# A two-layer conditioned block: the second layer's residual sums stay in PSUM for statistics and norm, ScalarE copies them to SBUF, and the steps get a new order

### Which function is being tuned?

```python
# first layer
nx = layer_norm(x, gamma, beta)
evidence = softmax((nx @ Wq) @ (bank @ Wk).T * H ** -0.5) @ (bank @ Wv)
combined = concatenate([nx, evidence, anchor])
routed = sum(expert_out * router_probs)
g = sigmoid(silu(combined @ gate_w1 + gate_b1) @ gate_w2 + gate_b2)
x = x + g * (routed @ out_w + out_b)
# second layer
x = x + gate_a * (self_attention(modulate(ln(x), shift_a, scale_a)) @ W_proj + b_proj)
x = x + cross_attention(ln(x), ln(context)) @ W_cproj + b_cproj
h = gelu(modulate(ln(x), shift_m, scale_m) @ W_mlp1 + b_mlp1)
x = x + gate_m * (h @ W_mlp2 + b_mlp2)
```

### Which lines change?

`delta` and `attn_proj_out` write the new residual sum into the PSUM bank that already holds the other addend, no longer into `res`. `stats` and `norm` of norms 4 to 10 read that bank. A new step `keep` on ScalarE waits for the statistics and copies the bank into `res`; `norm` waits for that copy, and the bank is free for another use once the norm is written. Later adds to `res` wait for the copy as well. All steps stand in a new order in START, ITEM, SIDE_WORK and END; of these lists a part is shown. The matmuls are the same.

```diff
+SUMS = {("gate2", 0): 4, ("gate2", 1): 5, **{("attn_proj", p): 6 + p for p in range(5)}}
...
     (6, 10): [("hat_out", 6)],
-    (6, 11): [("proj", 5)],
-    (6, 15): [("proj_out", 5)],
...
-    (14, 1): [("stats", 8)],
-    (14, 5): [("gate_rows", 2)],
-    (14, 11): [("gate_rows", 3)],
-    (14, 17): [("attn_t", 3)],
-    (14, 19): [("attn_t_out", 3)],
-    (14, 20): [("norm", 8)],
-    (15, 2): [("gate_rows_out", 2)],
-    (15, 8): [("attn_proj_out", 3)],
-    (15, 9): [("attn_proj", 3)],
-    (15, 13): [("stats", 9), ("hat_out", 8), ("hat", 8)],
-    (15, 15): [("mlp1", 0, 0)],
-    (15, 16): [("mlp1", 0, 1)],
-    (15, 18): [("norm", 9), ("hat", 9)],
-    (15, 20): [("mlp1", 0, 2), ("mlp1_out", 0, 0), ("hat_out", 9), ("mlp1_out", 0, 1), ("mlp1", 0, 3)]}
+    (13, 19): [("attn_proj_out", 2), ("keep", 8)],
+    (13, 20): [("stats", 8)],
+    (14, 19): [("attn_t_out", 3), ("gate_rows", 3), ("gate_rows_out", 3)],
+    (15, 2): [("attn_t", 3)],
+    (15, 4): [("norm", 8)],
+    (15, 6): [("attn_proj", 3)],
+    (15, 8): [("hat", 8)],
+    (15, 11): [("hat_out", 8)],
+    (15, 12): [("attn_proj_out", 3), ("stats", 9)],
+    (15, 16): [("mlp1", 0, 0)],
+    (15, 18): [("keep", 9), ("norm", 9), ("mlp1", 0, 1), ("mlp1", 0, 2), ("mlp1", 0, 3)],
+    (15, 19): [("mlp1_out", 0, 0)],
+    (15, 20): [("hat", 9), ("mlp1_out", 0, 1), ("mlp1_out", 0, 2)]}
...
         def read_by(kind, *which):
             if kind == "gate2":
-                return "delta", *which
+                return "norm", SUMS["gate2", which[0]]
+            if kind == "attn_proj":
+                return "norm", SUMS["attn_proj", which[0]]
...
-                o = claim(("gate2", g), "res_ready", res_turn["delta", g], ALL)
+                o = claim(("gate2", g), "hat_ready", norm_turn["stats", SUMS["gate2", g]], ALL)
...
-                o = claim(("attn_proj", p), "res_ready", res_turn["attn_proj_out", p], ALL)
+                o = claim(("attn_proj", p), "hat_ready", norm_turn["stats", SUMS["attn_proj", p]], ALL)
...
+            def tokens_of(n, j):
+                if n in sum_in:
+                    return tok(bank(sum_in[n]), j)
+                kind, b0, _ = NORMS[n]
+                return (ctx_tok if kind == "c" else res)[:, b0 + j, :]
...
             def stats_(n):
-                t = ctx_tok if kind == "c" else res
                 for j in range(nb):
-                    last = dve.bn_stats(bn[:, j, :], t[:, b0 + j, :])
+                    last = dve.bn_stats(bn[:, j, :], tokens_of(n, j))
...
             def norm_(n):
-                t = ctx_tok if kind == "c" else res
                 dve.wait_ge(S["rstd_made"], k)
+                if n in sum_in:
+                    dve.wait_ge(S["res_kept"], kept_turn["keep", n])
                 for j in range(nb):
-                    last = dve.tensor_scalar(hat[:, k % 2, j, :], t[:, b0 + j, :], moments[:, n, j, 0:1],
+                    last = dve.tensor_scalar(hat[:, k % 2, j, :], tokens_of(n, j), moments[:, n, j, 0:1],
                                              rstd[:, n, j:j + 1], ALU.subtract, ALU.mult)
...
             def add_to_res(key, b0, nb):
-                t = res[:, b0:b0 + nb, :]
-                dve.tensor_tensor(t, t, by_batch(bank(key))[:, 0:nb, :], ALU.add).then_inc(S["res_ready"], 1)
+                t, o = res[:, b0:b0 + nb, :], by_batch(bank(key))[:, 0:nb, :]
+                dve.tensor_tensor(o if key in SUMS else t, t, o, ALU.add).then_inc(S["res_ready"], 1)
 
             def delta_(g):
-                dve.tensor_tensor(t, t, o, ALU.add).then_inc(S["res_ready"], 1)
+                dve.tensor_tensor(o, t, o, ALU.add).then_inc(S["res_ready"], 1)
...
             def attn_proj_(p):
                 dve.wait_ge(S["attn_proj_made"], p + 1)
+                dve.wait_ge(S["res_kept"], kept_turn["keep", (4, 5, 6, 7, 7)[p]])
...
             def mlp2_(g):
                 dve.wait_ge(S["mlp2_made"], g + 1)
+                dve.wait_ge(S["res_kept"], kept_turn["keep", 8 + g])
...
+            def keep_(n):
+                key = sum_in[n]
+                _, b0, nb = NORMS[n]
+                act.wait_ge(S["moments_ready"], norm_turn["stats", n])
+                act.copy(res[:, b0:b0 + nb, :], by_batch(bank(key))[:, 0:nb, :]).then_inc(S["res_kept"], 1)
```

More of the change, by code:

```diff
@@ L51 @@
 OUTS = [(0, 0, HB), (0, HB, HB), (1, 0, HB), (1, HB, 2), (1, HB + 2, 2)]
+SUMS = {("gate2", 0): 4, ("gate2", 1): 5, **{("attn_proj", p): 6 + p for p in range(5)}}
 MLPS = [(0, HB, 8), (HB, 2, 9), (HB + 2, 2, 10)]
 START = [
-    ("hat_out", 0), ("warm", 6), ("warm", 4), ("late_rows",), ("kq_w",), ("stats", 0), ("v0", 0), ("v0", 1),
-    ("kq_w_out",), ("kq", 0), ("hat", 0), ("kq", 1), ("norm", 0), ("stats", 1), ("late_rows_out",), ("w2_t", 0),
-    ("v0_out", 0), ("row_cols",), ("kq_out", 0), ("w2_t_out", 0), ("s0", 0), ("norm", 1), ("kq_out", 1),
@@ L62 @@
[L62 to L81, removed]
+    ("stats", 0), ("v0_out", 0), ("warm", 6), ("warm", 4), ("late_rows",), ("kq_w",), ("late_rows_out",),
@@ new lines @@
+    ("v0", 0), ("kq_w_out",), ("norm", 0), ("hat_out", 0), ("stats", 1), ("kq_out", 0), ("kq_out", 1), ("norm", 1),
+    ("s0_out", 0), ("kq", 0), ("v0_out", 1), ("row_cols_out",), ("p0", 0), ("w2_t_out", 0), ("hat_out", 1),
+    ("p0_t_out", 0), ("anchor_out",), ("hat", 0), ("kq", 1), ("rows_out",), ("v0", 1), ("split", 0), ("s0", 0),
+    ("begin", 0, 0), ("row_cols",), ("hat", 1), ("w2_t", 0), ("s0_out", 1), ("ev_out", 0), ("hidden_out", 0, 0),
+    ("w2_out_out", 0), ("begin", 0, 1), ("router_out", 0), ("hidden_out", 0, 1), ("stats", 2), ("anchor",),
@@ new lines @@
+    ("begin", 0, 2), ("w2_out", 0), ("p0_t", 0), ("w2_t_out", 1), ("gate1_out", 0), ("rows",), ("s0", 1),
+    ("hidden_out", 0, 2), ("ev", 0), ("hidden_out", 0, 3), ("p0", 1), ("begin", 0, 3), ("mod",), ("mod_out",),
+    ("w2_out_out", 1), ("split", 1), ("hidden_out", 0, 4), ("p0_t_out", 1), ("stats", 3), ("hidden", 0, 0),
+    ("w2_t", 1), ("hidden", 0, 1), ("router", 0), ("norm", 2), ("hidden", 0, 2), ("hidden_out", 0, 5),
+    ("w2_out", 1), ("gate2_out", 0), ("norm", 3), ("probs", 0), ("probs_out", 0), ("gate1", 0), ("hat_out", 2),
@@ new lines @@
+    ("hat_out", 3), ("router_p", 0), ("expert_out", 0), ("hidden", 0, 3), ("p0_t", 1), ("hidden_out", 1, 0),
+    ("hidden", 0, 4), ("hidden", 0, 5), ("gate2", 0), ("expert_out", 1), ("ev", 1), ("ev_out", 1), ("expert", 0),
+    ("expert_out", 2), ("keep", 4), ("hat", 2), ("expert", 1), ("expert", 2), ("hat", 3), ("hidden_out", 1, 1),
+    ("expert", 3), ("router", 1), ("expert_out", 3), ("delta", 0), ("hidden", 1, 0), ("hidden", 1, 1),
+    ("stats", 4), ("gate1_out", 1), ("hat_out", 4), ("norm", 4), ("gate1", 1), ("hat", 4), ("router_out", 1),
@@ new lines @@
+    ("values", 0), ("hidden_out", 1, 2), ("hidden", 1, 2), ("proj", 0), ("consts",), ("proj_out", 0),
+    ("hidden", 1, 3), ("probs", 1), ("proj", 1), ("sel", 0, 0), ("probs_out", 1), ("proj_out", 1),
+    ("sel_out", 0, 0), ("router_p", 1), ("sel_out", 0, 1), ("sel", 0, 1), ("values_out", 0), ("sel_out", 0, 2),
+    ("sel_out", 0, 3), ("sel_out", 1, 0), ("sel", 0, 2), ("sel", 0, 3), ("sel", 1, 0), ("sel", 1, 1),
+    ("sel", 1, 2), ("values_out", 1), ("hidden", 1, 4), ("values", 1), ("sel", 1, 3), ("hidden", 1, 5),
@@ L83 @@
+    ("sel_out", 1, 1), ("scores", 0, 0), ("scores", 0, 1), ("scores", 0, 2), ("hidden_out", 1, 3),
+    ("sel_out", 1, 2), ("values", 2), ("scores", 0, 3), ("expert", 4), ("scores_out", 0, 0), ("scores_out", 0, 1),
+    ("guard_t", 0), ("scores_out", 0, 2), ("scores_out", 0, 3), ("expert", 5), ("values_out", 2)]
 ITEM = [
-    ("scores", 1, 0), ("scores", 1, 1), ("scores", 1, 2), ("scores", 1, 3), ("scores_out", 1, 0), ("probs1", 0, 0),
-    ("scores_out", 1, 1), ("probs1", 0, 1), ("scores_out", 1, 2), ("scores_out", 1, 3), ("probs1_out", 0, 0),
@@ L86 @@
-    ("probs1_out", 0, 1), ("probs1", 0, 2), ("mix", -1), ("probs1", 0, 3), ("mix_out", -1), ("guard_t", 1),
-    ("probs1_out", 0, 2), ("probs1_out", 0, 3), ("guard_t_out", 1)]
+    ("scores", 1, 0), ("scores", 1, 1), ("scores", 1, 2), ("scores", 1, 3), ("probs1", 0, 0), ("scores_out", 1, 0),
+    ("scores_out", 1, 1), ("scores_out", 1, 2), ("scores_out", 1, 3), ("probs1_out", 0, 0), ("probs1", 0, 1),
+    ("probs1", 0, 2), ("probs1_out", 0, 1), ("mix", -1), ("guard_t", 1), ("probs1", 0, 3), ("probs1_out", 0, 2),
@@ L90 @@
+    ("mix_out", -1), ("probs1_out", 0, 3), ("guard_t_out", 1)]
 SIDE_WORK = {
[L91 to L120, removed]
-    (4, 4): [("sel_out", 4, 0)],
[L122 to L126, removed]
@@ L127 @@
-    (5, 16): [("sel", 4, 3), ("norm", 6)],
-    (6, 4): [("hat", 6)],
-    (6, 10): [("hat_out", 6)],
-    (6, 11): [("proj", 5)],
-    (6, 15): [("proj_out", 5)],
[L132 to L140, removed]
@@ L141 @@
-    (9, 1): [("attn_t_out", 1)],
-    (9, 2): [("attn_t", 1)],
[L143 to L155, removed]
@@ L156 @@
-    (11, 4): [("sel_out", 7, 2)],
-    (11, 9): [("sel_out", 7, 3)],
```

(94 more changed lines are left out.)

### What does the profiler show before the change?

One profiled execution on the slowest core, in us unless ns is written; L12 is line 12 of the kernel. 1 busy time (PEld: TensorE's weight loads), 2 busy tenths in 40 slices (PEclk: granted clock), 3 DMA queues, 4 the chain that ended last, 5 costly groups with the idle time before them and its releaser, 6 DMA issues.

```text
span 201.0 us, 4333 instructions
## 1 busy us (share of the span) xinstructions
PE 186.7 (93%) x1558; PEld 134.7 (67%) x1558; DVE 150.6 (75%) x376; ACT 136.4 (68%) x294; POOL 112.4 (56%) x125
## 2 busy tenths in 40 slices
PE   6999999999999999699999969999898999797993
PEld 6869742994473697467677837677565678563983
DVE  2655573897774987979799995799977899983415
ACT  4266289226685536589779768788795897899341
POOL 2312999802015233855888666398784899983010
PEclk9999999999999999999999988999999999999999
DMA  5993000000004520420364230354122552100002
GB/s 158 345 412 123 0 2 2 3 0 0 0 0 100 119 45 0 111 52 0 91 132 95 55 94 15 88 121 107 42 69 44 132 115 55 28 0 0 5 0 104
DMA packets 7557, 14.39 MB, mean 72 GB/s; under 512 B 1520, under 2 KB 2032, under 8 KB 7536
## 3 DMA queue, kind: packets, MB, share of 16 engines
q1 hardware_dynamic: 7536, 14.12, 26.4%
HBM read 5.20 MB, written 0.52 MB: 28 GB/s over the span
## 4 chain that ended last, share of the span: by engine, by line
PE 61%; DVE 14%; POOL 6%; issue 6%; ACT 5%; DMA 5%; SPq 3%; ACTq 0%; DVEq 0%
PE banks L519 5%; PE banks L590 5%; PE banks L520 5%; DVE guard L1018 5%; PE banks L701 4%; PE banks L684 4%; PE banks L781 4%; DMA second_sb<-in_second_dram 4%; PE banks L440 3%; PE banks L704 3%; POOL arena L1296 3%; PE banks L645 3%; DVE hat L877 3%; PE banks L767 3%; PE banks L653 2%
## 5 line engine op out<-in xcount | busy, mean ns | idle before, releaser
L1296 POOL TENSOR_TENSOR arena<-arena 128x512 f16<-128x512 f32 x64 | 73.2, 1166 | 28.5 <-ACT arena L1191 28.3
L1188 ACT ACTIVATE arena<-banks 128x512 f32<-128x512 f32 x64 | 39.3, 614 | 12.2 <-PE banks L704 12.2
L1018 DVE TENSOR_REDUCE guard<-banks 128x4 f32<-128x512 f32 x64 | 40.0, 681 | 4.8 <-PE banks L684 4.6
L1191 ACT ACTIVATE arena<-banks 128x512 f16<-128x512 f32 x64 | 39.6, 618 | 0.0
L701 PE MATMUL banks<-diag,slots 128*128 128x512 f32 x64 | 31.8, 496 | 1.1 <-ACT arena L1191 0.6
L704 PE MATMUL banks<-guard_t,head_sel 128*128 128x128 bf16 x256 | 25.9, 225 | 0.0
L704 PEld LDWEIGHTS banks<-guard_t,head_sel 128*128 128x128 bf16 x256 | 14.8, 99 | 11.9 <-issue 9.9
L684 PE MATMUL banks<-diag,slots 128*128 128x512 f32 x64 | 20.4, 432 | 1.2 <-ACT slots L1177 1.0
L1126 ACT ACTIVATE arena<-banks,abias 128x128 f32<-128x128 f32 x56 | 15.7, 407 | 5.4 <-PE banks L520 4.7
L877 DVE TENSOR_SCALAR hat<-res,moments,rstd 128x128 f32<-128x128 f32 x32 | 13.5, 482 | 3.9 <-POOL rstd L1253 2.6
L1177 ACT CAST slots<-banks 128x512 fp32r<-128x512 f32 x24 | 13.1, 607 | 3.9 <-PE banks L655 3.9
(11 more groups left out here) (162 smaller groups left out, 390.3 us busy)
## 6 DMA issues: line engine op xcount, KB each, us to landing
diag<-slots SPq DMA_DIRECT2D x48, 128.0 KB, 2.4
diag<-slots SPq DMA_DIRECT2D x32, 64.0 KB, 2.0
hidden_sb<-in_hidden_w_dram SPq DMA_DIRECT2D x1, 768.0 KB, 8.5
layer_sb<-in_layer_dram SPq DMA_DIRECT2D x1, 768.0 KB, 10.1
late_sb<-in_late_dram SPq DMA_DIRECT2D x1, 640.0 KB, 10.3
hidden_sb<-in_hidden_w_dram SPq DMA_DIRECT2D x1, 580.5 KB, 6.2
res<-in_x_dram SPq DMA_DIRECT2D x2, 256.0 KB, 3.7
arena<-in_ctx_turned_dram SPq DMA_DIRECT2D x2, 256.0 KB, 4.4
```

The source lines that it names most:

```text
L1018: dve.tensor_reduce(guard[:, i % 2, c * HC:(c + 1) * HC], by_batch(bank(("scores", i, c))), AX_X, ALU.max, negate=True).then_inc(S["scores ...
L1188: act.activation(pf[:, n % PR, :], bank(("probs1", i, c)), ACT.Exp, scale=SCALE1)
L1191: act.activation(ph[:, i % 2, c, :], bank(("probs1", i, c)), ACT.Exp, scale=SCALE1)\
L1296: pool.tensor_tensor(pl[:, i % 2, c, :], pf[:, n % PR, :], ph[:, i % 2, c, :], ALU.subtract)\
```

### How long did it take before?

| | |
|---|---|
| time, median of 2 runs | 203.79 us (203.54 to 204.04) |
| the profiled execution: time, span | 202.8 us, 201.0 us |
| TensorE matmul, weight loads | 186.7 us (93%), 134.7 us (67%) |
| VectorE, ScalarE, GpSimd | 150.6 us (75%), 136.4 us (68%), 112.4 us (56%) |
| chain that ended last, by engine | PE 61%, DVE 14%, POOL 6%, issue 6%, ACT 5%, DMA 5% |
| TensorE idle, by stretch | 1.5 us in 0 to 8, 0.2 us in 8 to 70, 1.8 us in 70 to 85, 0.6 us in 85 to 100, 0.2 us in 100 to 115, 1.8 us in 115 to 130, 0.3 us in 130 to 145, 2.1 us in 145 to 160, 1.1 us in 160 to 175, 1.7 us in 175 to 183, none in 183 to 195, 3.0 us in 195 to 201 |

### What was predicted before the run?

The prediction took TensorE to bound the kernel, its matmuls covering 186.7 of 201.0 us. It summed 203.8 - 2.9 (norm waits) + 0.8 (copies) - 0.8 (order, end, shorter waits) = 200.9 us, between 197.8 and 204.4 us.

### Faster or slower?

Run time went down by 2.6%.

The changed kernel takes 198.12 us (median), the kernel before 203.87 us in the same comparison: a ratio of 0.974, 95% interval 0.9712 to 0.9768. The profiled executions differ by 4.6 us of span. The ratios in this document leave out slow executions, those over 1.5% above the fastest of their kernel: one of the kernel before (611.78 us), one with the new order alone (264.08 us, which is still in its median of 211.15 us; without it that is 210.54 us) and two of the last experiment (206.43 and 206.50 us, the second the profiled one).

What follows compares the result with a forecast made beforehand.

Steps and rivals of the forecast that it cites:

- The collision itself: At the norm: long instructions collide with GpSimd on SBUF, two taking 2.37 us beside its subtraction, 0.60 us with it idle.
- The instruction out of PSUM: At the norm: about 0.3 us an instruction whatever GpSimd does; over the 24 that move, 4.4 us less VectorE time.
- The statistics: On VectorE, before the norm: their instructions should stay near 281 ns.
- The wait for norms: TensorE's 5.5 us at transposes in four places: 1.7 us less near 180 us, about 0.4 us each elsewhere, together 2.9.
- The order as a small term of its own: New order of steps: 0.8 us of gain, from the end with earlier gate rows and from shorter waits.
- keeps TensorE's full start full: At the start: the new order leaves TensorE as fully busy as before; the 0.8 us gain comes from elsewhere.
- The copies on ScalarE: Seven copies, about 3.5 us, mostly hidden beside GpSimd's rstd; 0.8 us charged for delayed norms and exponentials.
- The way to the other side: Copies stall ScalarE and norms at seven places, all 3.5 us on the path: about 207 us; slower by over 2%, 0.09.

Runs made afterwards that it cites:

- the last experiment: The old order with sums in PSUM, copies 4 to 9 moved from just before their norm to right behind their statistics: 205.15 us, 1.0035 of the kernel before.

### Why was the prediction right in direction and range, and which of its steps failed?

The main cause of the gain: a norm that reads its operand out of PSUM is not held up by GpSimd's f32 subtraction, and this lets the new order put the norms into GpSimd's busy time while TensorE does other work. Neither half did it alone. With the new order alone the kernel took 211.15 us, with the PSUM sums alone 204.73 us, with both 198.12 us, against 203.87 us before. Some 3 us of the 204.73 us are two losses elsewhere in that run, a late last copy and a context norm of 7.78 us; without them it would be some 201.7 us, an estimate. In the changed kernel, pointing only the norm back at `res` cost 11.95 us (210.07 us); with GpSimd's subtraction cut from 512 to 16 columns as well, 13.6 us came back (196.48 us).

The forecast was 200.9 us in a range of 197.8 to 204.4 us, with a chance of 0.62 for a change within 2% and of 0.29 for the faster by over 2% that came. The measured 198.12 us lies 0.3 us inside the range: the gain of 5.75 us is twice the 2.9 us that were forecast.

- **The collision itself: right.** The prediction took the long norm instructions beside GpSimd for a collision on SBUF and said that reads of PSUM escape it. Both were shown: out of `res` four instructions took 4.06 us beside GpSimd and 1.11 us without it; out of PSUM 1.37 and 1.36 us. The Trainium skill, page "SBUF — State Buffer", section "Who interferes with whom", says that a `tensor_scalar` in a two-port mode of VectorE and a GpSimd instruction exclude each other, and that the later one waits for the whole of the other; the trace agrees for VectorE's side, with up to 1.28 us, out of `res` in the new order, for an instruction that takes 0.34 us alone.
- **The instruction out of PSUM: undersized.** Forecast about 0.3 us, from a 128x128 copy of 291 ns. Measured 403 ns, 394 at the least, where SBUF without a collision has 340 ns. The Trainium skill, page "VectorE: DVE Perf Modes", section "Why PSUM operands drop a tier", says that a PSUM operand bars the two-port mode; the 1.36 against 1.11 us for four agrees. The forecast also spread the mean of 482 ns over the 24 instructions that move, though it holds eight of some 340 ns that stay in SBUF: VectorE's time for norms out of `res` and PSUM fell by 3.0 us (13.5 to 10.5 us), not by 4.4 us. The statistics stayed, as forecast, at 285 against 281 ns.
- **The wait for norms: nearly right for norms that stay where they stood.** Forecast: 5.5 us less 2.9 us, by shortening each norm in its place. With the sums in PSUM in the old order the waits at those four places fell by 2.3 us, to 3.2 us; new waits of 0.64 us at a norm of the first layer's output and of 1.65 us at the last norm brought the sum back to 5.5 us. In the changed kernel all of it is gone; the rest went by the new order.
- **The order as a small term of its own: the step that failed.** The forecast was a sum of two parts, each priced by itself, with 0.8 us of gain for the order and the end. They depend on each other: the order cost some 7 us with the norm out of SBUF and gained 6.6 us with the norm out of PSUM (204.73 to 198.12 us). Of these 6.6 us some 3 us are the two losses of the old-order run; the other 3.6 us, an estimate, are what stands against the forecast 0.8 us.
- **The order "keeps TensorE's full start full" and gains at the end: half right.** The start stayed full (62.0 of 62 us from 8 to 70 us) and the first five attention items ended 0.6 to 1.8 us earlier. The end gave nothing, although the gate rows come earlier: TensorE was busy 4.96 us of the last 8 us before and 4.97 us after.
- **The copies on ScalarE: overcharged.** Forecast 0.8 us. ScalarE became busier by 5.4 us, 3.9 us of it the copies, but a norm waited for a copy only once, for 0.5 us. What the copies held back on ScalarE itself was not measured apart. Their price depends on their place in ScalarE's queue: in the old order, put just before the norms, they held norms for 4.7 us.
- **The clock: missing from the sum.** In the profiled execution of the kernel before, the 1.8 us that TensorE waited for the first norm after self-attention was followed by 3 us at a granted clock of 0.50, the lower of its two levels. The changed kernel shows 1.00 throughout. Over the executions of the kernel before that were run beside the experiments, those with a mean granted clock of 0.999 or 1.000 took 201.9 to 203.3 us, and those with 0.981 to 0.983 took 203.9 to 205.1 us, so that the clock goes with some 1.7 us between them. How much of the gain it makes is not shown: the profiled execution of the old order with the sums in PSUM had a mean clock of 1.000 too, and its matmuls were busy for 186.6 us, against 186.7 us before and 185.6 us in the changed kernel.
- **The way to the other side: not taken.** It was 207 us, by copies that stall ScalarE at seven places. The danger was elsewhere: had the norm stayed in SBUF, the same order would have cost 6 to 7 us (210.07 and 211.15 us).

### What carries over to other kernels?

Before pricing a new order by itself, look at which instructions it brings side by side: the same order cost some 7 us or gained 6.6 us, by where the residual sums lay. When an f32 VectorE instruction shows a maximum several times its minimum (here 334 to 1255 ns in one group), look at GpSimd's row beside the long ones. If they coincide, PSUM is a place where the operand is safe, at a small price (0.40 against 0.34 us), and if it was computed into PSUM anyway, leaving it there costs only the bank and a copy off the path.

### What did the runs show of the hardware?

The collision was one-sided here. Beside the norm out of `res` GpSimd's four subtractions took 4.50 us, as beside the norm out of PSUM, while VectorE's four instructions took 4.06 us out of `res` and 1.37 us out of PSUM. That is about 1.0 us for each out of `res`, near the 1.1 us of one subtraction.

The same pair of steps can collide more or less badly. The context norm (out of SBUF, four instructions) stands beside eight GpSimd memsets in the old order. In the kernel before, GpSimd and VectorE show:

```profile
26.23 7.49 POOL L1261 MEMSET diag<- 128x1024 f32 x8
```

```profile
26.31 3.83 DVE L877 TENSOR_SCALAR hat<-ctx_tok,moments,rstd 128x128 f32<-128x128 f32 x4 [1.25 <-POOL rstd L1253]
```

In the old order with the sums in PSUM, which leaves both steps as they were:

```profile
26.25 7.20 POOL L1283 MEMSET diag<- 128x1024 f32 x8
```

```profile
26.33 7.78 DVE L890 TENSOR_SCALAR hat<-ctx_tok,moments,rstd 128x128 f32<-128x128 f32 x4 [1.25 <-POOL rstd L1275]
```

One instruction took 7.20 us there, the length of the whole series of memsets, where in the kernel before the longest took 2.73 us. With the copies moved right behind the statistics, in the same order, it took 7.20 us again. Whether it does so in every execution is not shown, as one of each kernel was profiled. Why the one got through and the other did not was not tried.
